# Four chunks of the next batch's kernel matrix built in the mix stage of a graph layer, and its freed rows loaded in another order

**Trace summary.** One profiled execution on the slowest core, in us unless ns is written; L12 is line 12 of the kernel. 1 busy time (PEld: TensorE's weight loads), 2 busy tenths in 40 slices (PEclk: granted clock), 3 DMA queues, 4 the chain that ended last, 5 costly groups with the idle time before them and its releaser, 6 DMA issues.

```text
span 935.8 us, 13580 instructions
## 1 busy us (share of the span) xinstructions
PE 857.8 (92%) x4794; PEld 415.2 (44%) x4832; DVE 584.0 (62%) x1633; ACT 328.6 (35%) x678; POOL 240.4 (26%) x230
## 2 busy tenths in 40 slices
PE   4669989999899989999899998999989998999994
PEld 3434435443444534545354543545345453454531
DVE  4970379653795348853697437965379644886325
ACT  4433234341443423334243433433244341433400
POOL 1830038000570006500183003800057000750000
PEclk8999999999999999999999999999999999999997
DMA  8942797459954698457983679645895459840751
GB/s 342 404 184 70 284 414 242 175 164 339 368 170 180 181 399 303 152 193 243 410 299 96 227 281 419 241 160 197 310 381 186 180 171 386 323 155 8 236 229 23
DMA packets 79780, 227.59 MB, mean 243 GB/s; under 512 B 38624, under 2 KB 38752, under 8 KB 63328
## 3 DMA queue, kind: packets, MB, share of 16 engines
q1 hardware_dynamic: 79264, 226.65, 65.9%
q10 hardware_dynamic: 448, 0.07, 0.0%
HBM read 222.50 MB, written 4.19 MB: 242 GB/s over the span
## 4 chain that ended last, share of the span: by engine, by line
PE 72%; DMA 17%; DVE 8%; issue 2%; SPq 1%; DVEq 0%
PE ps_a L464 25%; DMA rows<-in_adj 17%; PE ps_o L512 17%; PE ps_t L447 9%; PE ps_t L392 6%; PE ps_c L447 4%; PE ps_a L407 2%; PE ps_c L392 2%; PE ps_v L407 2%; PE ps_o L524 2%; PE ps_c L421 1%; DVE rows L721 1%; PE ps_v L498 1%; PE ps_c L416 1%; DVE rows L713 1%
## 5 line engine op out<-in xcount | busy, mean ns | idle before, releaser
L371 POOL TENSOR_TENSOR shared<-shared,rows 128x512 f32<-128x512 f32 (+2 forms) x224 | 239.7, 1070 | 592.1 <-ACT shared L657 512.1
L512 PE MATMUL ps_o<-rows,xs 128*64 128x512 f32 x1024 | 251.6, 614 | 16.5 <-DVE xs L786 15.5
L605 ACT ACTIVATE ps_a<-ps_a 128x512 f32<-128x512 f32 (+3 forms) x216 | 115.1, 533 | 282.4 <-PE ps_a L407 219.6
L464 PE MATMUL ps_a<-rows,shared 128*64 128x512 f32 x640 | 179.5, 604 | 2.9 <-DVE shared L754 2.9
L713 DVE TENSOR_TENSOR rows<-rows,ps_t 128x512 f32<-128x512 f32 (+3 forms) x216 | 133.6, 618 | 37.4 <-PE ps_t L392 36.1
L392 PE MATMUL ps_t<-ident,rows 128*128 128x128 f32 x760 | 128.5, 288 | 27.3 <-DMA rows<-in_adj 22.7
L392 PEld LDWEIGHTS ps_t<-ident,rows 128*128 128x128 f32 x760 | 86.0, 144 | 120.5 <-DVE rows L713 43.2
L721 DVE SCALAR_TENSOR_TENSOR rows<-rows,ps_a 128x512 f32<-128x512 f32 (+3 forms) x216 | 133.4, 617 | 3.5 <-ACT ps_a L605 1.1
L777 DVE TENSOR_TENSOR square<-ps_v,d_out 128x512 f32<-128x512 f32 x16 | 11.1, 691 | 189.9 <-PE ps_v L498 189.9
L512 PEld LDWEIGHTS ps_o<-rows,xs 128*64 128x64 f32 x1024 | 63.9, 137 | 134.6 <-issue 117.5
L447 PEld LDWEIGHTS ps_t<-ident,rows 128*128 128x128 f32 x640 | 69.1, 141 | 63.1 <-issue 56.6
(11 more groups left out here) (90 smaller groups left out, 697.7 us busy)
## 6 DMA issues: line engine op xcount, KB each, us to landing
rows<-in_adj SPq DMA_DIRECT2D x128, 1024.0 KB, 10.4
rows<-in_adj SPq DMA_DIRECT2D x128, 512.0 KB, 7.8
rows<-in_adj SPq DMA_DIRECT2D x64, 256.0 KB, 7.5
xs<-in_x SPq DMA_DIRECT2D x8, 512.0 KB, 6.9
out<-xs SPq DMA_DIRECT2D x7, 512.0 KB, 3.8
out<-xs SPq DMA_DIRECT2D x2, 256.0 KB, 2.6
rows<-in_L_gnn_U SPq DMA_DIRECT2D x1, 128.0 KB, 2.1
weight<-in_L_gnn_weight ACTq DMA_DIRECT2D x2, 16.0 KB, 4.6
```

Source lines behind the costliest of these rows:

```text
L371: pool.tensor_tensor(acc, acc, rows[:, place(j, par), g * CW:g * CW + w], ALU.add).then_inc(acc_step, 1)
L464: last = pe.matmul(ps_a[C * half:C * half + C, phase, :], z[:, i], moving, start=first, stop=True, skip_group_check=True)
L512: last = pe.matmul(ps_o[C * q:C * q + C, h, :], xs[:, par, m, :], rows[:, place(m, par), g * CW:(g + 1) * CW], start=(m == spread_order[0] ...
L605: act.activation(gate_banks[c % 3][:, 0:w], gate_banks[c % 3][:, 0:w], ACT.Sigmoid).then_inc(gate_done, 1)
```

**Starting point.**

| | us |
|---|---|
| time, median of 3 (lowest, highest) | 937.29 (935.94, 937.37) |
| the profiled execution: its time, its span | 937.61, 935.8 |
| TensorE matmuls busy | 857.8 (92%) |
| VectorE busy | 584.0 (62%) |
| ScalarE busy | 328.6 (35%) |
| GpSimd busy | 240.4 (26%) |
| packets of the load queue, share of 16 engines' span | 65.9% |
| mean granted TensorE clock, share of full | 0.978 |

**Reference program.**

```python
Ws = 0.5 * (W + jnp.swapaxes(W, -1, -2))          # W = adj, 8 x 2048 x 2048
A = jax.nn.sigmoid(U @ U.T)                       # U: 2048 x 16
K = Ws * A[None, :, :]
d = jax.lax.rsqrt(jnp.maximum(K.sum(axis=-1), EPS))
K = K * d[:, :, None] * d[:, None, :]
x = layernorm(x + w_scale * jnp.einsum('bnm,bmc->bnc', K, x))
support = jnp.einsum('bnf,fo->bno', x, weight)    # 64 x 64
x = layernorm(x + jnp.einsum('bmn,bmo->bno', adj, support) + bias)
```

**Patch.** Chunks 0 to 3 (block rows 0 to 3) of the next batch and pieces 0 and 1 (row 4) of this batch are done near the end of the mix stage; the window begins with piece 2 and has 36 chunks in groups of three with a new `BEHIND`. The first `turn_y` comes one step earlier. Row 0 comes fifth in the order of the pieces, before row 8. The load of the next batch's row 4 is issued before the upper halves of rows 8 to 15 are loaded again, and those of rows 5, 6 and 7 in turn with them, after each pair of rows. VectorE builds the four chunks between the two layer norms; the banks of the gates are given out anew; ScalarE clears the column sums ahead of the window's gates instead of after the second; the first batch is built in groups of three instead of two.

```diff
-BEHIND = (2, 2, 1, 2, 1, 2, 1, 2, 1, 1, 2, 1, 1, 1)
+IN_MIX = 2
+BEHIND = (2, 2, 2, 2, 2, 1, 1, 2, 2, 1, 1, 0)
-CLEAR_AT = 1
+FIRST = 4
+IN_TURN = 3
@@ mix_plan
             diagonals(8),
+            ("turn_y",),
             ("rows", 1, [1]),
-            turn((3, 2), (2, 3), (3, 3)), ("turn_y",),
+            turn((3, 2), (2, 3), (3, 3)),
...
-            ("rows", 1, [7, 8, 9, 10, 11, 15])]
+            ("rows", 1, [7]), ("piece", 0), ("rows", 1, [8]), ("piece", 1),
+            ("build", [0, 1, 2], [0, 1]),
+            ("rows", 1, [9, 10]),
+            ("build", [3], [2, 3]),
+            ("rows", 1, [11, 15])]
@@ chunk_groups, window_plan
-    return [[0]] + [list(range(c, c + 3)) for c in range(1, len(chunks), 3)]
+    return [list(range(c, c + 3)) for c in range(FIRST, len(chunks), 3)]
-    n = LEAD
+    n = IN_MIX + LEAD
-    plan = [("piece", 0), ("piece", 1), ("turn", 0)] + [("piece", k) for k in range(2, n)]
+    plan = [("piece", IN_MIX), ("turn", 0)] + [("piece", k) for k in range(IN_MIX + 1, n)]
@@ graph_layers
-    spread_order = list(range(EARLY, T)) + list(range(EARLY))
+    spread_order = list(range(EARLY, HALF)) + [0] + list(range(HALF, T)) + list(range(1, EARLY))
+    next_order = [row for row in spread_order if row >= EARLY]
@@ gate banks
-        gate_banks = [ps_a[:, 0, :], ps_a[:, 1, :], ps_v[:, :]]
+        def gate_bank(c):
+            if c < FIRST:
+                return (ps_a[:, 0, :], ps_v[:, :])[c % 2]
+            return (ps_a[:, 0, :], ps_a[:, 1, :], ps_v[:, :])[(c - FIRST) % 3]
@@ SyncE
+                if not last:
+                    load_next(b, t, par, 0)
                 sp.wait_ge(y_ready, PHASES * b + PHASES)
-                for row in range(HALF, T):
-                    load_again(b, par, row, HALF, CHUNK * (row // CHUNK + 1))
+                for k, row in enumerate(range(HALF, T, 2)):
+                    for near in (row, row + 1):
+                        load_again(b, par, near, HALF, CHUNK * (near // CHUNK + 1))
+                    if not last and k < IN_TURN:
+                        load_next(b, t, par, 1 + k)
@@ load_next
-                sp.wait_ge(row_used, T * b + n + 1)
-                load_row(b + 1, t + par, 1 - par, spread_order[n])
+                row = next_order[n]
+                sp.wait_ge(row_used, T * b + spread_order.index(row) + 1)
+                load_row(b + 1, t + par, 1 - par, row)
@@ gate_chunk
-                if c >= 3:
+                if c in (2, 3, 4):
+                    pe.wait_ge(k_done, NCH * b + c - 1)
+                elif c >= 6:
                     pe.wait_ge(k_done, NCH * b + c - 2)
-                elif b > 0:
-                    if c < 2:
+                if b > 0:
+                    if c == 0:
+                        pe.wait_ge(y_out, PHASES * (b - 1) + 1)
+                    elif c == 1:
+                        pe.wait_ge(n0_step, N0_STEPS * PHASES * (b - 1) + Y_READ)
+                    elif c == 5:
                         pe.wait_ge(y_out, PHASES * b)
-                    else:
+                    elif c == 6:
                         pe.wait_ge(n0_step, N0_STEPS * (PHASES * b - 1) + Y_READ)
@@ turn_y, second phase
+                    if b < B - 1:
+                        pe.wait_ge(k_done, NCH * (b + 1) + FIRST)
@@ first batch
-            for c in range(0, NCH, 2):
-                for k in (c, c + 1):
-                    build_chunk(0, 0, 0, k)
-                for k in (c, c + 1):
-                    gate_chunk(0, k)
+            for some, gates in [([0, 1, 2], [0, 1]), ([3], [2, 3])] + [(group, group) for group in chunk_groups(chunks)]:
+                for c in some:
+                    build_chunk(0, 0, 0, c)
+                for c in gates:
+                    gate_chunk(0, c)
@@ VectorE
+            def build_first(b, par):
+                for some, ready in ([0, 1, 2], [0, 1]), ([3], [2, 3]):
+                    for c in some:
+                        add(b, par, c)
+                    for c in ready:
+                        multiply(b, par, c)
@@ VectorE, mix_batch
-                for phase in range(PHASES):
-                    norm0(b, par, phase)
+                norm0(b, par, 0)
+                if b < B - 1:
+                    build_first(b + 1, 1 - par)
+                norm0(b, par, 1)
```

More of the change, by code:

```diff
@@ L321, in load_next @@
             def load_next(b, t, par, n):
-                sp.wait_ge(row_used, T * b + n + 1)
-                load_row(b + 1, t + par, 1 - par, spread_order[n])
+                row = next_order[n]
+                sp.wait_ge(row_used, T * b + spread_order.index(row) + 1)
+                load_row(b + 1, t + par, 1 - par, row)
             def behind_the_spread(b, t, par, spread_before=True):
-                for n in range(T - EARLY):
+                for n in range(1 + IN_TURN, T - EARLY):
                     load_next(b, t, par, n)
@@ L390, in build_chunk @@
                     pe.wait_ge(sum_done, NCH * b + c - 2)
+                elif b > 0:
+                    pe.wait_ge(kt_done, NU * (b - 1) + done_by[NE - 3 + c])
                 for k, i in enumerate(blocks):
@@ L399, in gate_chunk @@
                 w = P * len(blocks)
-                if c >= 3:
+                if c in (2, 3, 4):
+                    pe.wait_ge(k_done, NCH * b + c - 1)
+                elif c >= 6:
                     pe.wait_ge(k_done, NCH * b + c - 2)
-                elif b > 0:
-                    if c < 2:
+                if b > 0:
[4 more added lines that the diff above has]
+                    elif c == 5:
                         pe.wait_ge(y_out, PHASES * b)
-                    else:
+                    elif c == 6:
                         pe.wait_ge(n0_step, N0_STEPS * (PHASES * b - 1) + Y_READ)
-                pe.matmul(gate_banks[c % 3][:, 0:w], u_left[:, j * P:(j + 1) * P], u_right[:, g * CW:g * CW + w],
+                pe.matmul(gate_bank(c)[:, 0:w], u_left[:, j * P:(j + 1) * P], u_right[:, g * CW:g * CW + w],
                           start=True, stop=True).then_inc(gate_ready, 1)
@@ L485, in mix_batch @@
                         turn_y(b, 0)
+                    elif step[0] == "piece":
+                        piece(b, b // 2, par, step[1])
+                    elif step[0] == "build":
+                        if b < B - 1:
+                            for c in step[1]:
+                                build_chunk(b + 1, b // 2 + par, 1 - par, c)
+                            for c in step[2]:
+                                gate_chunk(b + 1, c)
                     elif spread_before:
@@ L582, in _ @@
             mix_batch(B - 1, 1, True)
-            early = [n for n, (m, _) in enumerate(pieces) if m < HALF]
+            early = [n for n, (m, _) in enumerate(pieces) if m < HALF and n >= IN_MIX]
             late = [n for n, (m, _) in enumerate(pieces) if m >= HALF]
@@ L600, in _, with gate @@
         def _(act):
[L601 to L607, removed]
+            def gate(b, c):
+                j, g, blocks = chunks[c]
+                w = P * len(blocks)
+                act.wait_ge(gate_ready, NCH * b + c + 1)
+                act.activation(gate_bank(c)[:, 0:w], gate_bank(c)[:, 0:w], ACT.Sigmoid).then_inc(gate_done, 1)
             def degrees(b):
@@ L650, in mix_batch @@
                             leave_out(b - 1, h)
+                    elif step[0] == "build" and b < B - 1:
+                        for c in step[2]:
+                            gate(b + 1, c)
                     elif step[0] == "rows" and step[1] != left:
@@ L657, in clear_sums, with build @@
                 act.copy(shared[:, :], zero[:, :].to_broadcast([P, N])).then_inc(sums_zero, 1)
-            def build(b, spread=True):
-                gates(b, spread)
+            def build(b, first):
+                if b > 0:
+                    clear_sums()
+                for c in range(first, NCH):
+                    gate(b, c)
                 degrees(b)
@@ L677, in _ @@
             clear_sums()
-            build(0, spread=False)
+            build(0, 0)
             mix_batch(0, False)
-            build(1)
+            build(1, FIRST)
             spread_out(0)
@@ L683, in _ @@
                 mix_batch(2 * t + 1, True)
-                build(2 * t + 2)
+                build(2 * t + 2, FIRST)
                 spread_out(2 * t + 1)
                 mix_batch(2 * t + 2, True)
-                build(2 * t + 3)
+                build(2 * t + 3, FIRST)
                 spread_out(2 * t + 2)
@@ L705, in inverse_root, with add @@
                     link(dve.scalar_tensor_tensor(inv, fix, 1.5, inv, ALU.add, ALU.mult))
-            def build(b, par):
[L708 to L722, removed]
+            def add(b, par, c):
+                j, g, blocks = chunks[c]
+                w = P * len(blocks)
+                k = rows[:, place(j, par), g * CW:g * CW + w]
+                dve.wait_ge(flip_ready, NCH * b + c + 1)
```

(17 more changed lines are left out.)

**Outcome.** The edit cost 7.9% of the run time.

| | before | changed |
|---|---|---|
| time, median (lowest, highest), us | 936.62 (935.63, 937.37) | 1009.88 (1007.39, 1016.21) |
| ratio, 95% interval | | 1.0793 [1.0738, 1.0848] |
| span of the profiled execution, us | 935.8 | 1005.6 |
| TensorE matmuls busy, us | 857.8 (92%) | 877.5 (87%) |
| packets of the load queue, share of 16 engines' span | 65.9% | 62.4% |

A forecast was written before the change was run, and what follows sets the result against it. TensorE was taken as the bound, busy for 92% of the span. Terms of 2.2 + 0.75 + 0.7 - 0.5, about 3.1 us a window, seven times, gave 22 us, less 2 us: 917 us, range 903 to 930.

The forecast's parts named there:

- TensorE bounds the kernel: Whole kernel: TensorE is busy for 92% of the span, so a gain can come only from its waits in seven windows.
- The second layer norm: In each of seven windows, row 8's pieces wait 2.2 us for this norm; that wait should go.
- The work moved into the mix: Four chunks should fit VectorE's idle time in the mix stage, at under 0.5 us of new waits on its products.
- The waits for loads: Transposes' waits for freshly loaded rows in each window should only shrink, from 2.7 us to 2.
- the argument: At row 8 in the window: the same bytes precede its load and TensorE arrives sooner, so a new wait of about 2 us.
- Half of the time lost by the slow clock: After the window's two waits, a slow stretch estimated at 1.5 us a window; half expected back, 0.75 us in the sum.
- The strongest way to the other side: Row 8's chunks wait 5 us or more, the clock falls again; 0.5 us lost a window gives 941 us; slower 0.08.
- Its other part: In the same slower case, the second turn waits for the fourth chunk's product; no separate size given.
- The first batch's new grouping: In the first batch, the new grouping of its chunks was expected to cost 2 us.

**Why the prediction was wrong.**

The prediction was 917 us, 903 to 930, and faster; the kernel takes 1009.88 us. The main cause of the outcome is that the new order leaves too little of TensorE's work ahead of the next batch's chunks. In the window (the stage with the pieces, the products of this batch's rows with `adj`, and the next batch's chunks between them) a row can be loaded only when this batch's two pieces of it are through, and a load takes 4.6 to 5.8 us even on an empty queue. TensorE now asks for rows 5 to 8 before a full queue has delivered them, and the rows behind are freed too late for their loads to fit in. With the pieces alone paced as before, and all else of the change kept, the kernel took 954.39 us: 55.5 of the 73.3 us lost came back.

- TensorE bounds the kernel, and a gain can come only from its waits: right, and a loss could come the same way. Its waits for loaded rows rose from 23.1 to 89.9 us.
- The second layer norm, for which the pieces of row 8 waited 2.2 us a window, should be waited for no more: right, 15.5 us in all became 0.2 us.
- The work moved into the mix should cost under 0.5 us a window of new waits for VectorE: right for the mix, which grew from 45.0 to 49.0 us with TensorE busy in all of it. But at the window's end, where no pieces stand between the last chunks, the column sums now wait 0.9 us a window for VectorE. The prediction had no term for that.
- The waits for loads should shrink from 2.7 to 2 us a window, in effect one new wait at row 8 and none before or behind it. This is the step that failed: the waits were 12.1 us a window. It failed in three places.
  - Rows 5, 6 and 7 were still waited for, 4.2 us in the window looked at, against 2.9 us for rows 4 and 5 before. Their loads did go earlier, row 5's landing 9.4 us after the mix instead of 19.1 us; but TensorE asked for row 5 at 8.3 us instead of 17.5 us.
  - At row 8 the argument was right and the size wrong. The row landed 2.5 us sooner after the mix than before (24.2 against 26.7 us), with nearly the same bytes ahead of it in a full queue. TensorE reached its chunk 7 us sooner, 20.3 us after the mix (at 379.1 us) against about 27.4 us. The wait was 3.93 us, not 2.
  - For the rows behind row 8 the prediction had no term; they were waited for 4.3 us a window. Before, the lead of the pieces over the chunks was long at the window's beginning: row 8's load was issued some 15 us before its chunk. It was used up slowly, down to the last row. Row 0's two pieces in front of row 8 and fewer pieces ahead of the first chunks took it away from the start. With row 0's pieces put back at the end the kernel took 976.49 us and all waits after row 8's were gone, while those up to row 8 stayed. With only the pieces between the chunks moved forward it took 988.08 us.
- What makes a lost lead so dear is that it is a loop: load, chunk group, pieces, next load. Once the lead is used up, a load is on the chain from its issue to its landing again and again, four times behind row 8 in the changed window looked at. With row 0's pieces fifth and nothing else changed the kernel before took 1077.52 us, with turns of 7.1 to 9.7 us of which about 4.7 us were the load, and one of its windows moved only 203 GB/s against 265. The prediction had the warning in its own rows: the last row's load in the window before, 4.89 us, was already on the chain from its issue to its landing, with no lead left. It took this time as a price for row 8 and did not ask which rows it would come to.
- Half of the time lost by the slow clock should come back: wrong with the waits. The window's granted clock fell from 0.97 to 0.95, and over a mix and a window together TensorE was busy for 107.7 us instead of 106.4 us.
- The strongest way to the other side was a wait of 5 us or more for row 8 with the lower clock behind it, at 941 us: the right place, with a size that left out every row behind it. Its other part, that the turn back after the mix's second half waits for the fourth moved chunk, cost nothing.
- The first batch's new grouping was put at 2 us, and the stretch ahead of the first reload did grow by 2.0 us. That may be luck: with the pieces paced as before and the same grouping it grew by 0.5 us, and no run isolates the cause.

The loads in turn with the reloads, which might have been blamed, did no harm: with the old order of loads the changed kernel took 1018.49 us. Nor does moving the chunks bring anything by itself. The norm's result came 10.2 us after the mix's end both before and with the pieces paced as before; but with four chunks and two pieces already done in the mix TensorE was at row 8's pieces 5.9 us after it instead of 8.0 us. So these pieces waited 30.0 us in all for the norm instead of 15.5, and the kernel was still 17.8 us slower than before. Whether an order exists that has both the lead and the norm's time wasn't settled: twelve pieces ahead of the window's first chunk, with row 0 still fifth, gave 963.35 us, with a wait of 3.74 us for row 8 in a window, since its load was in a full queue.

**What to carry to other kernels.**

Where a buffer is reloaded behind its last reader, write down for every row the work that stands between its last read and its next first use, and set it against the load's time from issue to landing, for the last row as for the first: where other loads are queued it is the time behind them, elsewhere that on an empty queue. When that distance falls below the load's time, the load, the work that waits for it and the reader behind that work form a loop, and the loss is paid at every turn. Moving independent work out of a stage takes away the cover that it gave to loads and to other engines there. A load that is already on the chain once, near the stage's end, is the warning.

**What the runs showed of the hardware.**

A load of one row, 1 MB, issued in an empty queue landed after 4.6 to 5.8 us in the windows looked at; issued at a window's beginning, behind other loads, it took 7 to 16 us. The page "DMA: Bandwidth & Descriptors" of the Trainium skill, in its section "Anatomy of one DMA — SWDGE (gpsimd) path", gives a fixed cost of about 2.0 us and the bytes at 436 GB/s; by it a row would take some 4.4 us, an estimate for another issuing path than this kernel's. The loads traced here took 0.2 to 1.4 us more.

The clock fell after short waits. The windows of the changed kernel (us, busy times, granted clock, DMA share, GB/s), ahead of the wait for row 8, with it, and behind it:

```profile
368.00:378.00 10.00, 6.73 (x36) 2.88 (x36) 6.67 (x20) 2.48 (x6) 4.73 (x5) 1.00 1.00 407
378.00:383.00 5.00, 1.08 (x8) 0.84 (x8) 1.29 (x2) 0.00 (x0) 0.25 (x1) 0.71 0.98 405
383.00:387.90 4.90, 4.89 (x15) 1.82 (x15) 2.60 (x7) 1.56 (x3) 1.78 (x2) 0.60 0.16 69
388.00:393.00 5.00, 4.32 (x28) 2.31 (x26) 3.76 (x11) 1.24 (x3) 3.69 (x4) 1.00 0.76 229
```

After the wait of 3.93 us TensorE was busy throughout the 4.9 us to 387.9 us but was granted 0.60 of full speed on average, most of the time the lower of its two levels (1.2 of 2.4 GHz), and 8 piece matmuls took 2.70 us instead of 1.94. In the same 4.9 us the DMA engines were busy for 0.16 of the time: row 10's load was issued at 388.1 us, when its pieces were through.
